# A layernorm, attention and mixture-of-experts kernel on one core: logits from raw x, one routing pass for all tiles, W1 rows loaded per pair, a new order of the first stages

**Profiler page.** One profiled execution on the slowest core, in us unless ns is written; L12 is line 12 of the kernel. 1 busy time (PEld: TensorE's weight loads), 2 busy tenths in 40 slices (PEclk: granted clock), 3 DMA queues, 4 the chain that ended last, 5 costly groups with the idle time before them and its releaser, 6 DMA issues.

```text
span 168.0 us, 3565 instructions
## 1 busy us (share of the span) xinstructions
PE 132.7 (79%) x1024; PEld 119.1 (71%) x1024; DVE 126.0 (75%) x496; ACT 76.8 (46%) x194; POOL 94.2 (56%) x114
## 2 busy tenths in 40 slices
PE   7479990899968966499999999999999989980000
PEld 7377640855947866399999999899999989970000
DVE  6799399799399542349999999989889879830093
ACT  0415695246445551705666656656666444430000
POOL 3799999000077777777777776525554444654000
PEclk9956999579999999879999999999999999999555
DMA  5899901500012112112121111100000111001975
GB/s 151 226 339 336 283 24 49 207 2 0 4 32 65 48 48 63 51 50 61 51 65 38 44 33 47 35 24 25 20 31 31 42 42 34 15 16 34 315 263 171
DMA packets 10701, 14.34 MB, mean 85 GB/s; under 512 B 1901, under 2 KB 6817, under 8 KB 10684
## 3 DMA queue, kind: packets, MB, share of 16 engines
q1 hardware_dynamic: 7680, 8.77, 16.6%
q0 software_dynamic: 2272, 4.24, 8.6%
q10 hardware_dynamic: 732, 1.13, 1.8%
HBM read 9.91 MB, written 4.67 MB: 87 GB/s over the span
## 4 chain that ended last, share of the span: by engine, by line
PE 52%; DVE 28%; issue 7%; DMA 4%; ACT 4%; POOL 2%; ACTq 1%; POOLq 0%; DVEq 0%
PE bank L956 15%; PE bank L967 14%; DVE xn L581 10%; PE bank L845 3%; DMA qk<-ysel 3%; PE bank L911 3%; DVE csum L602 3%; PE bank L912 2%; PE bank L785 2%; PE bank L835 2%; PE bank L777 2%; PE bank L840 2%; DVE acc L633 2%; PE bank L792 2%; DVE acc L631 2%
## 5 line engine op out<-in xcount | busy, mean ns | idle before, releaser
L581 DVE TENSOR_SCALAR xn<-bank,minb,nmaxb 128x128 f32<-128x128 f32 x156 | 53.1, 404 | 9.7 <-PE bank L956 9.4
L344 POOL DMA_INDIRECT ysel<-tmp,pidx x39 | 38.4, 985 | 28.9 <-ACT tmp L761 24.3
L339 POOL DMA_INDIRECT xg<-zd,gidx x32 | 30.7, 960 | 26.0 <-DVE gidx L529 16.6
L956 PE MATMUL bank<-xgT,w1c 128*128 (+1 forms) x312 | 43.5, 284 | 1.2 <-ACT xgT L723 0.7
L967 PE MATMUL bank<-W2s,xn 128*128 x312 | 41.1, 275 | 0.0
L956 PEld LDWEIGHTS bank<-xgT,w1c 128*128 128x128 f32 x312 | 38.6, 195 | 2.6 <-ACT xgT L723 0.8
L967 PEld LDWEIGHTS bank<-W2s,xn 128*128 128x128 f32 x312 | 37.9, 192 | 0.2 <-issue 0.2
L761 ACT ACTIVATE tmp<-bank,gatep 128x128 f32<-128x128 f32 x39 | 14.3, 367 | 30.3 <-PE bank L967 29.5
L744 ACT ACTIVATE w1c<-W1s 128x512 f32 x39 | 24.4, 625 | 1.2 <-PE bank L956 0.8
L723 ACT ACTIVATE xgT<-bank,cols 128x128 f32<-128x128 f32 x32 | 14.3, 451 | 6.0 <-PE bank L926 6.0
L602 DVE SCALAR_TENSOR_TENSOR csum<-W2s,rb,csum 128x128 f32<-128x128 f32 x32 | 11.1, 348 | 0.6
(11 more groups left out here) (172 smaller groups left out, 205.8 us busy)
## 6 DMA issues: line engine op xcount, KB each, us to landing
W1s<-in_L_ffn_W_dram SPq DMA_DIRECT2D x1, 2048.0 KB, 9.0
zd<-zrow SPq DMA_DIRECT2D x2, 520.0 KB, 3.0
x_sb<-in_L_attn_x_dram SPq DMA_DIRECT2D x4, 256.0 KB, 3.8
qk<-ysel SPq DMA_DIRECT2D x2, 512.0 KB, 6.0
qk<-ysel ACTq DMA_DIRECT2D x2, 512.0 KB, 6.3
out_dram<-acc SPq DMA_DIRECT2D x4, 256.0 KB, 2.3
ysel<-tmp,pidx POOLq DMA_INDIRECT x39
xg<-zd,gidx POOLq DMA_INDIRECT x32, 2.5
```

Source lines behind the costliest of these rows:

```text
L339: g.indirect_dma_start(xg[:, i, :], None, zd[:, :], bass.IndirectOffsetOnAxis(ap=gidx[:, i:i + 1], axis=0)).then_inc(xg_in[i], 16)
L344: g.indirect_dma_start(ysel[:, :], bass.IndirectOffsetOnAxis(ap=pidx[:, j:j + 1], axis=0), ys[:, j, :], None, bounds_check=K * N - 1, oob_ ...
L581: last = v_.tensor_scalar(hT[:, j % 4, c, :], h_ps[j % 3][:, c, :], minb[:, c, j:j + 1], nmaxb[:, c, j:j + 1], ALU.add, ALU.max)
L956: last = t_.matmul(h_ps[j % 3][:, c, :], w1c[:, j % 4, c * P:(c + 1) * P], xgT[:, bass.ds(window_of(j, e), 1), :].rearrange("p o c -> p (o ...
```

**Old kernel.**

| what | before |
|---|---|
| time, median of 3 runs | 170.48 us |
| time of the profiled execution, and its span | 170.19 us, 168.0 us |
| busy: TensorE (PE), VectorE (DVE), ScalarE (ACT), GpSimd (POOL) | 132.7, 126.0, 76.8, 94.2 us |
| share of the chain that ended last: PE, DVE, issue, DMA, ACT | 52%, 28%, 7%, 4%, 4% |
| mean granted clock of TensorE, share of full speed | 0.912 |
| first window's gather is issued | 45.97 us |
| relu steps of the loop begin: at 83.52 and, 12 pairs later, 107.45 us | 1.99 us a pair |
| first products begin: at 110.11 and, 11 pairs later, 131.40 us | 1.94 us a pair |
| last result is scaled (ACT L761); first read-back lands and is added (DVE L631) | 150.82; 159.87 us |
| additions end; span ends | 165.28; 168.0 us |

**Reference program.**

```python
xn = layernorm(x)                                   # per token
# attention branch
m = relu(xn @ nm_w1 + nm_b1) @ nm_w2 + nm_b2
q, k, v = m @ q_w + q_b, m @ k_w + k_b, m @ v_w + v_b
attn = softmax(mask(q @ k.T / sqrt(128), |i - j| <= 32)) @ v
# expert branch: a second layernorm of xn, with gamma and beta
z = layernorm(xn) * gamma + beta
scores, idx = top_k(softmax(z @ Wr + br), 2)
full_e = relu(z @ W1[e] + b1[e]) @ W2[e] + b2[e]
c = einsum('ef,efh->eh', relu(b1), W2) + b2
ffn = z_in + sum_k scores_k * (full[idx_k] - c[idx_k] + c.sum(0))   # z_in = xn
out = x + attn + ffn
```

**Change tried.** The router no longer uses the normalized x: TensorE turns x itself, and the router's weights are centered by a product with a matrix (1 - 1/128 on the diagonal, -1/128 elsewhere), so that the product with raw x needs only a factor per token, which VectorE applies afterwards to all 16 tiles in one operation. The best experts are then taken for all tiles in one pass. The normalized x is made by ScalarE, and the second scaling of it by GpSimd. The places are told in float16 by one table where there were two. The additions of x and xn on GpSimd move between the first 8 gathers, and the bias of the values is added when VectorE evicts them. TensorE does scores of two sequences before the places are told and the values after. W1 no longer lies whole in the core's memory: 256 KB of it are loaded for each pair, at an address from a register, into the four buffers that ScalarE's copies filled before. The relu of the last quarter of each pair moves from VectorE to ScalarE, in two operations (L581 does all four quarters before). The first four windows are turned between attention steps. The read-back is split into halves of a sequence on two queues, and the last sequence is added and stored in halves. The sums of constants are spread over 28 steps of the loop instead of 16.

```diff
+            sp.dma_start(zt, zrow[:, :, :]).then_inc(z_out, 16)
+
+
+            sp.wait_ge(ej_ok, 1)
+            known = {}
+            for j in range(NP):
+                if j % GR == 0:
+                    known.update(zip(range(j, NP), experts_of(j, min(GR, NP - j), mybir.EngineType.SP)))
+                if j >= 4:
+                    sp.wait_ge(h_t, j - 3)
+                sp.dma_start(w1c[:, j % 4, :], W1[bass.ds(known[j], 1), :, :].rearrange("o h f -> (o h) f")
+                             ).then_inc(w1c_in[j % 4], 16)
...
-                sp.wait_ge(out_ok, b + 1)
-                sp.dma_start(ot[:, of(b), :], acc[:, of(b), :]).then_inc(stored, 16)
-            sp.wait_ge(stored, 16 * B)
+                sp.dma_start(yk[:, TB * b:TB * b + TB // 2, :, :],
+                             yt[:, TB * b:TB * b + TB // 2, :, :]).then_inc(yk_in[b], 16)
+            for i, ts in enumerate(PARTS):
+                sp.wait_ge(out_ok, i + 1)
+                sp.dma_start(ot[:, ts, :], acc[:, ts, :]).then_inc(stored, 16)
+            sp.wait_ge(stored, 16 * len(PARTS))
...
+            def roots(b):
+                pool.wait_ge(var_ok, b + 1)
+                g.tensor_tensor(root[:, b, :, :], var2[:, b, :, :], expo[:, :, :], ALU.pow).then_inc(root_ok, 1)
...
+                pool.wait_ge(xn_ok, b + 1)
+                pool.wait_ge(r2_ok, b + 1)
+                g.tensor_tensor(zrow[:, of(b), 0:H], xn[:, of(b), :], r2[:, of(b)].unsqueeze(2).to_broadcast([P, TB, H]),
+                                ALU.mult).then_inc(z_ok, 1)
+
...
             for i in range(NW):
                 g.indirect_dma_start(xg[:, i, :], None, zd[:, :],
                                      bass.IndirectOffsetOnAxis(ap=gidx[:, i:i + 1], axis=0)).then_inc(xg_in[i], 16)
+                if i < 2 * B:
+                    ts = slice(TB // 2 * i, TB // 2 * i + TB // 2)
+                    g.tensor_tensor(acc[:, ts, :], x_sb[:, ts, :], xn[:, ts, :], ALU.add).then_inc(base_ok, 1)
...
+                                 ALU.add).then_inc(var_ok, 1)
+
+            def norm_scales(b):
                 dve.wait_ge(root_ok, b + 1)
-                for i in range(TB):
-                    t = TB * b + i
-                    last = v_.tensor_scalar(xn[:, t, :], x_sb[:, t, :], mv[:, t, 0:1], root3[:, b, 0, i:i + 1],
-                                            ALU.subtract, ALU.mult)
-                last.then_inc(xn_ok, 1)
-                v_.tensor_tensor(r2[:, of(b)], root3[:, b, 1, :], root3[:, b, 2, :], ALU.mult).then_inc(r2_ok, 1)
...
+
+
+            dve.wait_ge(logit_t, 1)
             dve.wait_ge(br_in, 16)
+            dve.wait_ge(wgc_ok, 1)
             v_.tensor_tensor(br_bc[:, :], br_bc[:, :], sums_ps, ALU.add).then_inc(brb_ok, 1)
+            v_.tensor_tensor(scaled[:, :, :].rearrange("p (b t) e -> p b t e", b=B),
+                             logit_ps.rearrange("p (b t) e -> p b t e", b=B),
+                             root[:, :, 1, :].unsqueeze(3).to_broadcast([P, B, TB, E]), ALU.mult).then_inc(scaled_ok, 1)
             dve.wait_ge(brb_ok, 1)
-            choose(0)
-            norm_apply(3)
-            dve.wait_ge(vb_in, 16)
-            dve.wait_ge(kqb_ok, 1)
-            v_.tensor_tensor(vb_bc[:, :], vb_bc[:, :], vb_ps, ALU.add).then_inc(vb_ok, 1)
...
+            dve.wait_ge(scaled_ok, 1)
+            v_.tensor_tensor(lg[:, :, :], scaled[:, :, :], br_bc[:, :].unsqueeze(1).to_broadcast([P, NT, E]),
+                             ALU.add).then_inc(lg_ok, 1)
+            dve.wait_ge(lg_ok, 1)
+            for t in range(NT):
+                last = v_.max(best[:, t, :], lg[:, t, :])
+            last.then_inc(best_ok, 1)
+            dve.wait_ge(best_ok, 1)
+            v_.tensor_tensor(rel[:, :, :], best[:, :, :], best[:, :, 0:1].to_broadcast([P, NT, E]),
+                             ALU.subtract).then_inc(rel_ok, 1)
+            for t in range(NT):
+                last = v_.max_index(bidx[:, t, :], best[:, t, :], lg[:, t, :])
+            last.then_inc(idx_ok, 1)
...
-            then(v_.tensor_tensor(in_win[:, :, :], iota_w[:, :].unsqueeze(1).to_broadcast([P, TK, NW]),
-                                  wf[:, :].unsqueeze(2).to_broadcast([P, TK, NW]), ALU.is_equal))
-            v_.tensor_scalar(told[:, :, 0, :], in_win[:, :, :], iota_p[:, 0:1], None, ALU.mult)
-            v_.tensor_tensor(told[:, :, 1, :], in_win[:, :, :],
-                             iota_w[:, 0:TK].unsqueeze(2).to_broadcast([P, TK, NW]), ALU.mult).then_inc(told_ok, 1)
+            with nc.allow_low_precision("whole numbers up to 2048 are exact in float16"):
+                then(v_.tensor_tensor(in_win[:, :, :], iota_w[:, :, :], wf[:, :].unsqueeze(1).to_broadcast([P, NW, TK]),
+                                      ALU.is_equal))
+                v_.tensor_tensor(told[:, :, :], in_win[:, :, :], told_v[:, :].unsqueeze(1).to_broadcast([P, NW, TK]),
+                                 ALU.mult).then_inc(told_ok, 1)
             for u in range(TK):
...
+            def take_values(b):
+                dve.wait_ge(v_t, b + 1)
+                v_.tensor_tensor(v[:, b, 0:TB, :], v_ps[b % 2], vb_bc[:, :].unsqueeze(1).to_broadcast([P, TB, H]),
+                                 ALU.add).then_inc(v_ok, 1)
...
+            dve.wait_ge(vb_in, 16)
+            dve.wait_ge(kqb_ok, 1)
+            v_.tensor_tensor(vb_bc[:, :], vb_bc[:, :], vb_ps, ALU.add).then_inc(vb_ok, 1)
+            maxima(0)
+
 
             dve.wait_ge(told_t, 1)
-            then(v_.tensor_copy(u_f[:, :], told_ps[:, NW:2 * NW]))
-            v_.scalar_tensor_tensor(didxp[:, E - 1:E - 1 + NW], told_ps[:, 0:NW], float(TK), u_f[:, :], ALU.mult, ALU.add)
-            then(v_.scalar_tensor_tensor(didx[:, :], told_ps[:, 0:NW], float(TK), u_f[:, :], ALU.mult, ALU.add))
+            then(v_.tensor_scalar(didx[:, :], told_ps, float(MID), None, ALU.add))
             v_.tensor_scalar(gidx[:, :], didx[:, :], 1, None, ALU.logical_shift_right).then_inc(gidx_ok, 1)
+            dve.wait_ge(vb_ok, 1)
+            take_values(0)
+            v_.tensor_copy(didxp[:, E - 1:E - 1 + NW], didx[:, :])
             then(v_.tensor_scalar(kth[:, :], didx[:, :], 1, None, ALU.bitwise_and))
             v_.tensor_copy(kthf[:, :], kth[:, :])
+            take_values(1)
+            maxima(1)
+            take_values(2)
...
+            take_values(3)
             then(v_.tensor_tensor(first_j[:, :], start_w[:, :], iota_e[:, :], ALU.add))
+            dve.wait_ge(v4_t, 1)
+            v_.tensor_tensor(v[:, :, TB, :], v4_ps, vb_bc[:, :].unsqueeze(1).to_broadcast([P, B, H]),
+                             ALU.add).then_inc(v4_ok, 1)
+            dve.wait_ge(consts, 2)
...
             v_.tensor_scalar(oh8[:, :], ej[0:E, :], iota_p[0:E, 0:1], None, ALU.is_equal).then_inc(oh8_ok, 1)
-            maxima(0)
+            probs_turned(0)
+            maxima(2)
+            dve.wait_ge(bias_t, 1)
+            v_.tensor_scalar(minb[:, :, :], bias_ps[:, 0:FC - 1, :], 0.0, None, ALU.min)
+            v_.tensor_copy(lastb[:, :], bias_ps[:, FC - 1, :])
+            v_.tensor_scalar(nmaxb[:, :, :], bias_ps, 0.0, -1.0, ALU.max, ALU.mult).then_inc(bias_ok, 1)
+            attended(0)
+            probs_turned(1)
+            maxima(3)
+            attended(1)
...
             then(v_.scalar_tensor_tensor(place[:, :], ej[:, :], -float(P), iota_l[:, :], ALU.mult, ALU.add))
+            probs_turned(2)
             v_.tensor_tensor(under[:, :], place[:, :], lo[:, :], ALU.is_lt)
...
-            maxima(1)
+            attended(2)
+            probs_turned(3)
...
             a_.activation(warm[:, :], warm[:, :], ACT.Exp)
 
+            def x_turned(b):
+                act.wait_ge(x_t, b + 1)
+                a_.activation(xnT[:, b, :], x_ps[b % 2].rearrange("p t c -> p (t c)"), ACT.Copy).then_inc(xT_ok, 1)
+
+            def normed(b):
+                act.wait_ge(post, 2 * b + 1)
+                for i in range(TB):
+                    t = TB * b + i
+                    last = a_.activation(xn[:, t, :], x_sb[:, t, :], ACT.Identity, bias=nmr[:, t:t + 1],
+                                         scale=root[:, b, 0, i:i + 1])
+                last.then_inc(xn_ok, 1)
...
+            a_.activation(cols[:, 0:2], cols_ps[:, 0:2], ACT.Copy).then_inc(cols_ok, 1)
+            act.wait_ge(wr_in, 16)
+            act.wait_ge(cols_ok, 1)
+            a_.activation(wg[:, :], wr_sb[:, :], ACT.Copy, scale=cols[:, GA:GA + 1]).then_inc(wg_ok, 1)
+            x_turned(0)
+            act.wait_ge(wgc_t, 1)
+            a_.activation(wgc[:, :], wgc_ps, ACT.Copy).then_inc(wgc_ok, 1)
+            for b in range(1, B):
+                x_turned(b)
+            normed(0)
+            act.wait_ge(cols_t, 2)
+            a_.activation(cols[:, 2:NR], cols_ps[:, 2:NR], ACT.Copy).then_inc(cols_ok, 1)
             act.wait_ge(w2T_t, 1)
             a_.activation(w2T[:, :], w2T_ps, ACT.Copy).then_inc(w2T_ok, 1)
             xn_turned(0)
...
+            normed(1)
```

(133 more changed lines are left out.)

454 lines of the change are left out of this document (167 added, 287 removed).

**After the run.** New time over old: 1.045, so slower.

The changed kernel takes 178.41 us, the median of 4 runs (177.55 to 179.47), against 170.62 us for the kernel before on the same chip: a ratio of 1.045 (95% interval 1.041 to 1.049). It is 7.8 us slower. (Medians are of all runs; ratios leave out runs over 1.5% above the fastest of their kernel, and none is given where too few were left.)

What follows compares the result with a forecast made beforehand. No engine alone was taken to bound the kernel until the first expert product; in the loop, TensorE bounded the second stretch. 170.5 - 7.5 (front) - 0.8 (loop) - 1.5 (tail) = 160.7 us; predicted 160.5, range 155 to 166.

Steps and rivals of the forecast that it cites:

- The step that puts the mask near 20 us and the rank product near 26: Front: logits from raw x and fewer, larger vector operations give the mask near 20 us; ScalarE's order puts ranks near 26.
- the next one, from ranks at 26 to places at 36.5 us: Front, behind the rank product: places at 36.5 us, 8 us earlier, based on 12 us from mask to one-hot rows' end.
- The step behind the places: Places to expert loop: attention 5.5 us earlier, near 48.5 us, then about 14.5 instead of 16.6 us; together 7.5 us saved.
- The loop's -0.8 us: Expert loop: VectorE loses one relu in four; about 14 pairs go from 1.99 to TensorE's 1.94 us, saving 0.8 us.
- The tail's -1.5 us: Behind the loop: halves read back in order let the additions start sooner, saving 1.5 us.
- The rival named: Loop: ScalarE's added operations make every pair 2.2 us, 39 pairs give back some 10 us, 171 us; chance of slower 0.04.

**Why the prediction was wrong.**

It forecast 160.5 us (155 to 166) by three gains: places told 8 us earlier and 7.5 us kept until the expert loop, 0.8 us in the loop, 1.5 us behind it. Measured were 178.41 us against 170.62. In the profile the first expert product began 16.3 us later than forecast (79.33 against 63.0): 9.8 us of that came before the places were told, 6.5 us behind.

**The main cause: a 0.28-us addition in the wrong place of VectorE's order.** The changed order puts the first attention scores on TensorE ahead of telling the places. They are written into a PSUM bank that still holds the bias sum of the values, and VectorE reads that sum only behind its 32 one-hot rows, at 35.98 us. TensorE sits idle for 8.71 us (27.65 to 36.36), with two score steps, the last keys and queries and the telling of the places queued behind. They then take 10.0 us at a granted clock of 0.72. From the rank product to the places told it is 21.3 us. With that one addition moved ahead of the ranks it is 11.7 us, and the kernel took 168.44 us instead of 178.41. With the addition left late but the places told ahead of the scores it is 11.7 us too; attention then starts later behind the places, and the kernel took 173.87 us. With the wait kept but the idle stretch filled by idle products the same work took 7.3 us at clock 1.00, and the kernel 175.26: about 3 of the 10 us are the clock, some 7, by difference, the wait. The Trainium skill, "PSUM — Partial Sum Buffer", section "Engine vs sequencer instructions", says that the queue of VectorE is strictly first in, first out and that matmuls start and complete in program order; by that rule one unfinished wait holds all that stands behind it, and this trace agrees (8.71 us).

**The step that puts the mask near 20 us and the rank product near 26 held**: 20.75 and 25.07 us were measured. For the rank product there is some luck in it: in seven other profiles of kernels alike up to there it came at 26.2 to 29.7 us.

**The step that failed is the next one, from ranks at 26 to places at 36.5 us, 8 us earlier than before**: they were told at 46.34, although the one-hot rows were done at 36.07. The forecast took from the profile before only the 12 us from the mask to the end of the rows. By those the rows alone would have ended at 38, so its 36.5 does not follow from them, and it put TensorE's share behind the rows at nothing, without a reason; before it was 2.4 us (41.87 to 44.30). What TensorE had to do first, and what that in turn waited for, was in the diff: the scores moved ahead of the telling, and the addition they wait for, done at 20.72 us before, moved behind the rows.

**The step behind the places was mis-sized.** It had 12 us from the places (36.5) to attention (48.5) and 14.5 instead of 16.6 us from there to the first expert product, 26.5 us in all. Measured were 16.2 and 16.8 us, 33.0 in all, and 33.2 with the addition repaired; before the change it was 26.2. The values and their evictions, the list of experts and the pair biases now stand between the places and attention; TensorE waits 4.47 us for that list and goes on at clock 0.51. The tables of pairs stand ahead of an eviction that TensorE waits 2.72 us for. Putting attention's evictions first gave 3.1 us of the stretch back, attention ahead of the list 2.9, and both, with an earlier read of the expert numbers by TensorE, 5.6. So even with the addition repaired the change gains little over the kernel before (168.44 us, ratio 0.984). With the early addition, the tables of pairs behind attention's evictions, the early read, the ranks first, the list of experts and the pair biases ahead of the values, and 40 products on ones at the start instead of 26, the stretch took 24.7 us and the kernel 155.54, against 170.89 before on the same chip. So the new parts, with their calls in another order and 40 products at the start, gain more than was forecast.

**The loop's -0.8 us measured -0.7, but not by the lighter relu that the sum went by, so the number was met at least in part by luck.** The reasons given were VectorE's lighter relu and the W1 copies off ScalarE. With all four quarters back on VectorE the loop took 71.2 us against 71.7: no gain from the move. With 35 of the 39 loads of W1 left out it took 71.64 against 71.56: no cost from the loads. TensorE bounds the loop: it is busy 71.0 of the 72.0 us from 88 to 160, and its two products hold 41% of the chain that ended last. No run put the W1 copies back on ScalarE. What made the 0.7 us is open.

**The tail's -1.5 us held in sign and about in size**: -1.4 in the two profiles, and 1.2 us when only the new tail was put into the kernel before (169.48 us, ratio 0.992). That is the upper end: over all thirteen profiles with the new tail it took 15.8 to 16.8 us from the last result to the end of the span, against 17.2 before.

**The rival named, 2.2 us a pair on ScalarE (171 us), did not happen**: first to last result took 72.2 us, or 1.90 a pair. The kernel became slower in a way that the prediction did not name, though it gave slower a chance of 0.04.

**What to carry to other kernels.**

When a diff reorders calls, follow for each moved call which buffer it writes and who must have read it, and look up where that reader now stands in its own engine's order; a stage that ends earlier on one engine says nothing of the engine that must take it over. Idle time that the trace puts down to "issue" in front of a product can be such a wait: look for the row of another engine that ends just then (here a product at 36.36 us, and an addition that ended at 36.26). Between a table and the work that needs it, put only what that work needs, and let bookkeeping follow.

**What the runs showed of the hardware.**

**TensorE's speed in the front varies between executions.** In kernels that are alike up to there, with 26 products on ones at the start, the router's last 24 products took 2.74 us in one of eight profiled executions, that of the changed kernel itself, and 3.07 to 5.13 in the others, and the rank product came at 25.1 to 26.6 or, with 5.1 us, at 28.2 to 29.7. The granted clock in the stretch of these products was 1.00 at 2.74 us, 0.87, 0.71 and 0.62 at 3.07, 3.72 and 4.18, and 0.50 in two of the four executions with 5.12 or 5.13. In the other two the profile gives 1.00 for products as slow, which nothing here explains. With 40 products at the start they took 2.74 us in all four profiled executions, at 0.99 to 1.00. The runs of one kernel with 40 (161.73 us) lay within 0.7 us; another with 40, with all of the relu on VectorE, still spread over 6.4 us, so this is not all of the spread, and the rest is open.

**Small operations of VectorE took longer beside GpSimd's work.** Timeline of VectorE in the kernel with the bias sum early, attention ahead of the list of experts and its evictions ahead of the tables (163.02 us):

```profile
48.45 0.67 DVE L545 CAST didxp<-didx 128x32 f32<-128x32 int32 x1
...
50.37 0.61 DVE L550 TENSOR_TENSOR first_j<-start_w,iota_e 128x8 f32<-128x8 int32 x1
...
52.38 0.71 DVE L557 TENSOR_SCALAR oh<-ej,iota_p 8x39 f32<-8x39 f32 x1
```

and of GpSimd in the same execution:

```profile
48.34 0.73 POOL L365 TENSOR_TENSOR acc<-x_sb,xn 128x256 f32<-128x256 f32 x1
...
50.21 0.73 POOL L365 TENSOR_TENSOR acc<-x_sb,xn 128x256 f32<-128x256 f32 x1
...
52.31 0.74 POOL L365 TENSOR_TENSOR acc<-x_sb,xn 128x256 f32<-128x256 f32 x1
```

Each of the three ends 0.04 to 0.05 us behind an addition of GpSimd (49.12 and 49.07, 50.98 and 50.94, 53.09 and 53.05). In the kernel that took 155.54 us the cast falls between two additions and the second operation ahead of all of them, and these two took 0.17 us each. The Trainium skill, "SBUF — State Buffer", section "🔬 SBUF: two separate sides", has an exclusive lock on a pair of ports that GpSimd shares with those VectorE operations that run in a two-port mode or, against a GpSimd operation that reads SBUF, have two inputs there; the first to start holds it for its whole instruction. The rows of the second operation, with two inputs in SBUF, fit it; whether the cast ran in such a mode no run here shows. Additions are not all of it. The third operation took 0.60 us in the kernel of 155.54 us too, ahead of every addition but while GpSimd issued its first gather, and another small operation took 0.78 us while GpSimd issued a gather, and did not end with an addition.
